# Combine weights of the experts: spread over the partitions by DRAM reads, and down products four steps late

### Which function is being tuned?

```python
x = hidden_states.reshape(-1, H)                       # 2048 tokens, H = 256
probs = softmax(x @ gate_weight.T)                     # 32 experts
top_vals, top_idx = top_k(probs, 8)
renorm = top_vals / sum(top_vals); cum = cumsum(renorm)
num_keep = minimum(sum(cum < 0.8) + 1, 8)              # experts kept per token
rw = top_vals * (arange(8) < num_keep); rw = rw / sum(rw)
combine = sum(one_hot(top_idx, 32) * rw[..., None], axis=1)
for e in range(32):                                    # dense: every expert, every token
    g, u = split(x @ gate_up_proj[e].T, 2)             # 96 values each
    acc += ((silu(g) * u) @ down_proj[e].T) * combine[:, e, None]
```

### Which lines change?

The pick products, their constant and the bf16 parts of the combine weights are gone. The combine weights are transposed in fp32, copied to SBUF and stored to a DRAM tensor; for each step two DMAs read the rows of the tile's experts back, broadcast over the partitions, into one of 12 `share` buffers of 128 x 512 fp32 (256 KB). `hid` multiplies by that buffer, two steps after `gated`, which has three buffers. Down products come four steps behind gate and up, and four steps of products stand ahead of the transposes of the combine weights. The first three `gated` operations stand between routing operations.

```diff
+LAG = 4
+        comb_scratch = nc.dram_tensor("comb_scratch", (EXPERTS, T), FP32).ap()
-        pick = tmp("pick", [96, TILES, 128], BF16)
+        share = tmp("share", [128, STEPS, BLK])
-        PREP_STEPS = (3, 4, 6, 7, 9, 10)
+        PREP_STEPS = (3, 5, 6, 8, 9, 10)
...
+            def store_comb(tt):
+                ...
+                sp.dma_start(comb_scratch[:, at], comb_T[:, at]).then_inc(comb_stored[tt], 16)
+            def load_shares(p, i):
+                tt, c = divmod(i, TILES)
+                if p == 0:
+                    sp.wait_ge(comb_stored[tt], 16)
+                else:
+                    sp.wait_ge(hid_done, (p - 1) * STEPS + i + 1)
+                for tile, rows, e, _ in SEGMENTS:
+                    if tile == c:
+                        sp.dma_start(share[rows[0]:rows[1], i, :],
+                                     comb_scratch[4 * p + e:4 * p + e + 1, BLK * tt:BLK * tt + BLK].broadcast_to([rows[1] - rows[0], BLK])
+                                     ).then_inc(share_loaded[i], 16)
...
+            for p in range(PERIODS):
+                for i in range(STEPS):
+                    load_shares(p, i)
+                if p + 2 < PERIODS:
+                    load_weights(p + 2, p + 2)
...
-                    if rs >= 1:
-                        high(s - 1, rs - 1, 0)
+                    if rs >= 3:
+                        high(s - 3, rs - 3, 0)
...
+            def weigh(s, rs, p):
+                dve.wait_ge(gated_done, s + 1)
+                hold(dve, share_loaded[rs % STEPS], p * 32 + 32)
+                if rs >= 2:
+                    dve.wait_ge(hid_lo_done, s - 1)
+                nc.vector.tensor_tensor(hid[:, rs % 2, :], gated[:, rs % 3, :], share[:, rs % STEPS, :], ALU.mult).then_inc(hid_done, 1)
...
             def period(p, rp, weight):
                 for i in range(STEPS):
-                    if i % 3 == 2 and rs >= 3:
-                        accumulate(*q)
+                    if i % 3 == 1 and rs >= LAG + 3:
+                        accumulate(*((p, (i - 7) // 3) if i >= 7 else (p - 1, (i + 5) // 3)))
-                    nc.vector.tensor_tensor(gated[:], bank(2 + rs % 2), silu_g[:, rs % 2, :], ALU.mult).then_inc(gated_done, 1)
+                    if rs >= 3:
+                        gate(s, rs)
                     if weight is not None:
-                        nf4_step(weight, (rp - 1) * STEPS + i, False)
-                    dve.wait_ge(ce_ready, s + 1)
+                        nf4_step(weight, (rp - 1) * STEPS + i - 1, False)
                     if rs >= 2:
-                    nc.vector.tensor_tensor(hid[:, rs % 2, :], bank(4), gated[:], ALU.mult).then_inc(hid_done, 1)
+                        weigh(s - 2, rs - 2, p if i >= 2 else p - 1)
...
-                    if rs >= 2:
+                    if rs >= LAG:
                         products(s, rs)
...
-                        project_down(s - 2, rs - 2)
-                    combine_rows(s, rs, slot)
+                        project_down(s - LAG, rs - LAG)
```

More of the change, by code:

```diff
@@ L23 @@
 BLOCKS = B * S // BLK
+STEPS = TILES * BLOCKS
 GROUPS, PER_GROUP = 8, 2
@@ L181, in program, with entry_sb @@
         phase = ctx.enter_context(ExitStack())
-        XN4 = tmp("XN4", [128, 2, 4, D])
         XT_hi = tmp("XT_hi", [128, 2, T], FP32R)
         XT_lo = tmp("XT_lo", [128, 2, T], FP32R)
[L185 to L194, removed]
+        entry = ctx.enter_context(ExitStack())
+        def entry_sb(name, shape, dt=FP32):
+            return entry.enter_context(nc.sbuf_tensor(name, shape, dt))
+        XN4 = entry_sb("XN4", [128, 2, 4, D])
+        gate_nat = entry_sb("gate_nat", [EXPERTS, D])
+        gate_hi = entry_sb("gate_hi", [128, 2, 128], FP32R)
+        gate_lo = entry_sb("gate_lo", [128, 2, 128], FP32R)
+        logits_T = entry_sb("logits_T", [EXPERTS, 2, BLK])
+        probs_r = entry_sb("probs_r", [128, B, EXPERTS])
+        route_a = entry_sb("route_a", [128, B, EXPERTS])
+        route_s = entry_sb("route_s", [128, B])
+        top = entry_sb("top", [128, B, TOP_K])
+        cum = entry_sb("cum", [128, B, TOP_K])
+        kept = entry_sb("kept", [128, B, TOP_K])
         wanted = cum
-        comb_parts = tmp("comb_parts", [128, B, 3, EXPERTS], BF16)
-        comb_T = tmp("comb_T", [96, T], BF16)
-        comb_4 = tmp("comb_4", [96, 2, T], BF16)
-        pick = tmp("pick", [96, TILES, 128], BF16)
+        entry.close()
+        share = tmp("share", [128, STEPS, BLK])
         raw_gu = tmp("raw_gu", [128, 2, 2, TILES, D])
@@ L206, in program @@
         silu_g = tmp("silu_g", [128, 2, BLK])
-        gated = tmp("gated", [128, BLK])
+        gated = tmp("gated", [128, 3, BLK])
         hid = tmp("hid", [128, 2, BLK])
+        entry = ctx.enter_context(ExitStack())
+        comb_T = entry_sb("comb_T", [EXPERTS, T])
+        entry.close()
         hid_hi = tmp("hid_hi", [128, 3, BLK], FP32R)
@@ L277, in program @@
         norm_step = sem("norm_step"); norm_done = sem("norm_done")
-        gate_loaded = sem("gate_loaded"); raw_loaded = sem("raw_loaded"); comb_loaded = sem("comb_loaded")
+        gate_loaded = sem("gate_loaded"); raw_loaded = sem("raw_loaded"); share_loaded = [sem(f"share_loaded{i}") for i in range(STEPS)]
         moe_consts = sem("moe_consts")
@@ L283, in program @@
         route_step = sem("route_step"); route_exp = sem("route_exp"); route_in = sem("route_in"); comb_split = sem("comb_split")
-        comb_psum = sem("comb_psum"); comb_read = sem("comb_read")
+        comb_psum = sem("comb_psum"); comb_read_act = sem("comb_read_act"); comb_read_dve = sem("comb_read_dve")
+        comb_stored = [sem(f"comb_stored{i}") for i in range(BLOCKS)]
         w_psum = sem("w_psum"); w_hi = sem("w_hi"); w_lo = sem("w_lo")
-        gate_ready = sem("gate_ready"); up_ready = sem("up_ready"); ce_ready = sem("ce_ready")
+        gate_ready = sem("gate_ready"); up_ready = sem("up_ready");
         silu_done = sem("silu_done"); gated_done = sem("gated_done"); hid_done = sem("hid_done")
@@ L382, in program @@
         S2, S3 = 2 * B, 3 * B
-        STEPS = TILES * BLOCKS
         ACC_ALL = 2 * PERIODS * BLOCKS + 2
-        BACK = {6: (0,), 8: (1,), 9: (2,), 11: (3,), None: range(4, B // 2)}
+        BACK = {8: (0,), 9: (1,), 11: (2,), None: range(4, B // 2)}
         def back_bank(pair):
-            return 0 if pair > 4 and pair % 2 else 5
+            return 4 + pair % 2
         LOOP0 = range(1, 4)
@@ L494, in load_weights @@
                                  down_cols(down, p)[128 * k:128 * k + 128]).then_inc(raw_loaded, 16)
[L496 to L504, removed]
+            def store_comb(tt):
+                if tt % 2 == 0:
+                    sp.wait_ge(comb_read_act, tt // 2 + 1)
+                else:
+                    sp.wait_ge(comb_read_dve, tt // 2 + 1)
+                at = slice(BLK * tt, BLK * tt + BLK)
+                sp.dma_start(comb_scratch[:, at], comb_T[:, at]).then_inc(comb_stored[tt], 16)
[3 more added lines that the diff above has]
+                    sp.wait_ge(comb_stored[tt], 16)
+                else:
+                    sp.wait_ge(hid_done, (p - 1) * STEPS + i + 1)
[4 more added lines that the diff above has]
+                                     ).then_inc(share_loaded[i], 16)
             load_weights(0, 0)
             load_weights(1, 1)
[L508 to L514, removed]
+            for tt in range(BLOCKS):
+                store_comb(tt)
+            for p in range(PERIODS):
[3 more added lines that the diff above has]
+                    load_weights(p + 2, p + 2)
             for i in range(3):
@@ L649, in _ @@
             rstd_of(12, 4, B + 16, 7)
[L650 to L661, removed]
             nc.gpsimd.memset(acc[:], 0.0).then_inc(acc_done, 2)
@@ L937, in period @@
                     nc.scalar.activation(silu_g[:, rs % 2, :], bank(rs % 2), ACT.Silu).then_inc(silu_done, 1)
-                    if rs >= 1:
-                        high(s - 1, rs - 1, 0)
+                    if rs == 3:
+                        for tt in (0, 2):
+                            act.wait_ge(comb_psum, tt + 1)
+                            nc.scalar.copy(comb_T[:, BLK * tt:BLK * tt + BLK], psum[0:EXPERTS, 4 + tt, :]).then_inc(comb_read_act, 1)
+                    if rs >= 3:
+                        high(s - 3, rs - 3, 0)
                     if i in PREP_STEPS and rp + 1 < PERIODS:
@@ L950, in _ @@
             period(PERIODS - 1, PERIODS - 1)
-            high(PERIODS * STEPS - 1, PERIODS * STEPS - 1, 0)
+            for r in (3, 2, 1):
+                high(PERIODS * STEPS - r, PERIODS * STEPS - r, 0)
             def heads_of(v):
@@ L1232, in over, with gate @@
                 return v.unsqueeze(2).to_broadcast([128, B, n])
+            def gate(s, rs):
+                dve.wait_ge(silu_done, s + 1)
+                dve.wait_ge(up_ready, s + 1)
+                if rs >= 3:
+                    dve.wait_ge(hid_done, s - 2)
```

(69 more changed lines are left out.)

### Where does the old version spend its time?

The page is one execution under the profiler, slowest core; times in us unless marked ns, Lnnn a source line. Parts: engine busy times, 40 slices in busy tenths (PEclk is TensorE's granted clock), DMA queues, the critical chain, the costliest instruction groups (busy, mean ns, idle before and its releaser), DMA issues. The chain is left out here.

```text
span 1102.8 us, 18310 instructions
## 1 busy us (share of the span) xinstructions
PE 938.3 (85%) x6113; PEld 663.6 (60%) x6135; DVE 747.4 (68%) x1319; ACT 420.9 (38%) x685; POOL 367.1 (33%) x483
## 2 busy tenths in 40 slices
PE   4589999998866499999999999999994387877997
PEld 3255555555544377777777777767773255545775
DVE  6568788888765647886588648874366478875554
ACT  4055665665463132223222222223223034425453
POOL 7634454453143122222322222222238224313000
PEclk9589999999979699999999999999996699999999
DMA  6423443443012101010101001010005998950001
GB/s 181 97 50 80 86 80 77 85 88 73 14 34 56 45 1 46 1 46 1 46 0 25 19 16 28 7 34 0 1 1 136 96 100 93 99 61 2 15 24 39
DMA packets 61183, 54.65 MB, mean 50 GB/s; under 512 B 17726, under 2 KB 58974, under 8 KB 59586
## 3 DMA queue, kind: packets, MB, share of 16 engines
q1 hardware_dynamic: 57234, 51.37, 25.9%
q10 hardware_dynamic: 3888, 2.49, 1.1%
HBM read 30.85 MB, written 9.47 MB: 37 GB/s over the span
## 5 line engine op out<-in xcount | busy, mean ns | idle before, releaser
L672 POOL TENSOR_TENSOR hid_lo<-hid,hid_hi 128x512 fp32r<-128x512 f32 x96 | 125.7, 1310 | 360.7 <-ACT hid_hi L929 360.7
L1094 DVE TENSOR_REDUCE row_max<-psum 128x2 f32<-128x512 f32 x256 | 160.2, 683 | 36.7 <-PE psum L1559 36.1
L1668 PE MATMUL psum<-XT_hi,wgu_hi 128*128 128x512 f32 x384 | 165.6, 431 | 0.0
L1669 PE MATMUL psum<-XT_lo,wgu_hi 128*128 128x512 f32 x384 | 152.3, 397 | 0.0
L1670 PE MATMUL psum<-XT_hi,wgu_lo 128*128 128x512 f32 x384 | 152.2, 396 | 0.0
L860 ACT ACTIVATE probs<-psum 128x1024 f32<-128x1024 f32 x128 | 124.4, 1022 | 64.5 <-PE psum L1587 55.9
L937 ACT ACTIVATE silu_g<-psum 128x512 f32<-128x512 f32 x96 | 57.6, 600 | 229.4 <-PE psum L1670 229.2
L1323 DVE TENSOR_TENSOR gated<-psum,silu_g 128x512 f32<-128x512 f32 x96 | 66.1, 688 | 90.7 <-PE psum L1670 69.7
L1559 PE MATMUL psum<-Kst,Qst 96*128 96x256 bf16 x512 | 94.5, 292 | 15.3 <-DMA Kst<-st_scratch 10.4
L1330 DVE TENSOR_TENSOR hid<-psum,gated 128x512 f32<-128x512 f32 x96 | 66.3, 691 | 59.8 <-PE psum L1755 42.2
L1587 PE MATMUL psum<-Qst,Kst 128*128 128x256 bf16 x512 | 81.9, 286 | 20.6 <-DMA Qst<-max_rows 17.8
(11 more groups left out here) (289 smaller groups left out, 1725.3 us busy)
## 6 DMA issues: line engine op xcount, KB each, us to landing
st_scratch<-parts SPq DMA_DIRECT2D x16, 384.0 KB, 4.5
Kst<-st_scratch SPq DMA_DIRECT2D x96, 64.0 KB
Qg<-parts_g SPq DMA_DIRECT2D x48, 128.0 KB, 6.4
Kg<-parts_g SPq DMA_DIRECT2D x48, 128.0 KB, 6.9
Qst<-st_scratch SPq DMA_DIRECT2D x16, 192.0 KB
raw_gu<-_L_ffn_gate_up_proj_dram SPq DMA_DIRECT2D x32, 96.0 KB, 2.0
raw_d<-in_L_ffn_down_proj_dram SPq DMA_DIRECT2D x16, 192.0 KB, 2.9
X<-in_x_dram SPq DMA_DIRECT2D x4, 512.0 KB, 4.7
```

Source lines behind the costliest of these rows:

```text
L672: nc.gpsimd.tensor_tensor(hid_lo[:, rs % 3, :], hid[:, rs % 2, :], hid_hi[:, rs % 3, :].bitcast(FP32), ALU.subtract).then_inc(hid_lo_done, 1)
L1094: nc.vector.tensor_reduce(row_max[:, h, :], front_bank(n + h).rearrange("p (t m) -> p t m", t=2), AX.X, ALU.max).then_inc(front_used, 1)
L1668: mm(out_ap, w_hi_ap, m_hi, start=first, stop=False)
L1669: mm(out_ap, w_hi_ap, m_lo, start=False, stop=False)
```

### How fast was the old version?

| | before |
|---|---|
| time, median of 3 | 1108.06 us (1108.05 to 1109.61) |
| profiled execution: time | 1104.62 us |
| profiled execution: span of the core | 1102.8 us |
| mean granted TensorE clock | 0.938 |
| TensorE products, busy | 938.3 us (85%) |
| VectorE, busy | 747.4 us (68%) |
| ScalarE, busy | 420.9 us (38%) |
| GpSimd, busy | 367.1 us (33%) |

### What did the forecast say?

The prediction took TensorE to set the pace in the experts' steps. Its sum was 22 - 4 + 3.5, some 21 to 22 us less: 1086 us, with 1077 to 1096 eight times in ten.

### What happened to the run time?

Change in run time: -2.8%.

The changed kernel takes 1078.52 us (median of 4 runs, 1075.79 to 1080.86) against 1108.05 us before: ratio 0.9724, 95% interval 0.9699 to 0.975. The profiled executions differ by as much: spans of 1102.8 and 1074.0 us, 28.8 us.

The account below looks back on a forecast made before the run.

Parts of the forecast that it names:

- the first term: Experts' steps on TensorE: each removed pick product shortens its step by its place; 96 times 0.23 is 22 us gained.
- a loss that was expected: First down product of a block: TensorE's wait for VectorE's sum grows, about 18 times 0.23, 4 us lost.
- The start gains 3.5 us: Routing, ahead of the first `hid`: two more steps of products fit, 5.5 us, less 2 us for DRAM.
- the way through DRAM costs 2 us of it: At the start: the way through DRAM takes longer than the copies before, estimated to cost 2 us.
- The tail is even: End of the expert stage: taken as even, neither gain nor loss in the sum.
- The rival, broadcast reads of 256 KB a step that can't keep up: Experts' steps: each waits 0.5 us for its share, 48 us against 22 gained, about 1134 us; chance of slower 0.06.

### Why was the prediction right?

The time fell inside the range, and the first term was right; the rest of the sum was not. The main cause of the 29.5 us is the pick products: with 84 of the 96 taken out of the kernel before, and no tile moved, the time fell from 1107.56 to 1088.9 us and the expert stage (first gate product to last down product) by 18.7 us. The time came out 7.5 us below the forecast because a loss that was expected did not come, the start gained more, and an effect that was in no term of the sum, the place of the weights, added 4 to 5 us; a longer tail took 3.7 us back. With the weights moved off their place it was 1083.2 and 1083.4 us, which lies in the range too: the unforeseen effect is not what made the forecast hold.

1. *Each pick takes one place of 0.23 us on TensorE (the distance from one product's start to the next), 96 make 22 us.* Right. The 84 picks measured 0.222 us each; 96 at that price are 21.3 us. On the timeline of the changed kernel the next gate product now follows the last down product in one place:

```profile
608.15 0.40 PE L1693 MATMUL psum<-hid_hi,wd_lo 128*128 128x512 f32 x1
608.38 0.39 PE L1691 MATMUL psum<-XT_hi,wgu_hi 128*128 128x512 f32 x1
```

2. *Some 4 us are lost because TensorE's wait for VectorE's sum over periods grows by each pick's place.* Wrong, and this step failed most plainly: TensorE waited 12.7 us before, 12.5 us with the picks taken out, and 12.3 us in the steps of the changed kernel (15.2 us in all, less one wait of 2.9 us ahead of the last three steps' down products). The prediction held VectorE's way to the sum for fixed. But `hid` itself had waited for the pick, 42.2 us in 45 waits before and 9.6 us in 10 with 84 picks out, so that VectorE got time back ahead of the sum too. That this is why the wait did not grow is argued from these waits and the order of work; no run parts it off.

3. *The start gains 3.5 us: two more steps of products fit into the routing (5.5 us), and the way through DRAM costs 2 us of it.* Right in its mechanism, too small. From the first product to the first one after the routing TensorE took 24.3 us before and 22.4 us after, with two more steps done in it. From the transposes of the combine weights to the first `hid` it took 5.7 us before (368.37 to 374.08) and 7.9 us after (366.53 to 374.42): the way through DRAM is 2.2 us longer, close to the 2 us that the prediction put down without a row for it. But the prediction left out the four operations ahead of the transposes that split the weights into bf16 parts, 2.3 us, which go; and of the way through DRAM only the 0.77 us wait below reaches TensorE, the rest lies beside the fifth step's products. Kernel before, the first of the four operations, the transposes and the first `hid`:

```profile
365.98 0.43 DVE L1277 CAST comb_parts<-probs_r 128x512 bf16<-128x512 f32 x1
...
368.37 1.94 PE L1781 MATMUL psum<-ident_b,comb_parts 128*96 128x128 bf16 x16 [11.95 <-DVE comb_parts L1280]
...
374.08 0.69 DVE L1330 TENSOR_TENSOR hid<-psum,gated 128x512 f32<-128x512 f32 x1
```

The chain on the timeline of the changed kernel, from the last routing operation to the first down product's inputs:

```profile
365.78 0.69 DVE L1308 TENSOR_TENSOR probs_r<-probs_r,route_s 128x512 f32<-128x512 f32 x1
366.53 3.60 PE L1794 MATMUL psum<-ident,probs_r 128*32 128x128 f32 x16 [5.66 <-DVE probs_r L1308]
...
368.20 2.97 SPq L512 DMA_DIRECT2D comb_scratch<-comb_T  x4
...
371.68 0.78 PE L1691 MATMUL psum<-XT_hi,wgu_hi 128*128 128x512 f32 x1
...
374.42 0.69 DVE L1262 TENSOR_TENSOR hid<-gated,share 128x512 f32<-128x512 f32 x1 [3.58 <-DMA share<-comb_scratch]
...
375.15 0.62 ACT L938 CAST hid_hi<-hid 128x512 fp32r<-128x512 f32 x1 [5.27 <-DVE hid L1262]
...
377.28 0.47 PE L1691 MATMUL psum<-hid_hi,wd_hi 128*128 128x512 f32 x1 [0.77 <-POOL hid_lo L681]
```

The first `hid` waits 3.58 us for its share, the first down product 0.77 us for what follows from it. 1.9 us, plus 24 places of 0.23 us, less 0.8 us make the start some 6.6 us better, by these rows; no run took the start by itself.

4. *The tail is even.* Wrong: from the last down product to the next sublayer it took 13.1 us before and 16.7 us after. On VectorE the last block's sum now stands behind two pairs of rows that are brought back after the last down product. TensorE's last transposes of the stage wait for it, and so does GpSimd, which then clears and fills the next sublayer's tiles; TensorE's first transpose there waits for the last of these, `floor`, in both kernels (7.37 us before, 8.42 us after). Timeline of the changed kernel, TensorE with the wait, then VectorE with the sum, then GpSimd:

```profile
794.27 1.04 PE L1768 MATMUL psum<-ident,acc 128*128 128x128 f32 x8
800.39 1.97 PE L1768 MATMUL psum<-ident,acc 128*128 128x128 f32 x8 [5.08 <-DVE acc L1320]
```

```profile
799.07 1.27 DVE L1320 TENSOR_TENSOR acc<-psum,acc 128x512 f32<-128x512 f32 x2
```

```profile
800.40 0.52 POOL L694 MEMSET mask_qk<- 128x512 bf16 x1 [4.93 <-DVE acc L1320]
...
810.49 0.19 POOL L721 TENSOR_SCALAR_AFFINE_SELECT floor<-floor 128x1 f32<-128x1 f32 x1
```

Before, that sum came 0.4 us after the last down product's start (829.29 and 828.87 us), now 5.0 us after it (799.07 and 794.04 us).

5. *Not in the sum at all: each remaining product follows the one before it 4 ns sooner.* With 192 unused bytes ahead of the weights, which put their start within 256 bytes at 128 instead of 192, the distance from product to product fell from 0.2325 to 0.2286 us in the kernel before without picks, and its time from 1088.9 to 1084.9 us. Moving the split weights by 64 or 128 bytes in the changed kernel, where they start at 128, put the distance back to 0.232 us and the time up from 1078.5 to 1083.2 and 1083.4 us. That is 4 to 5 us of the 29.5, from a side effect of which tiles were dropped.

6. *The rival, broadcast reads of 256 KB a step that can't keep up.* It did not happen: after the start no `hid` waited for its share (3.8 us in two waits in all, 3.58 of them by the first `hid`).

In the expert stage of the profiled executions, 33.5 us less: 18.7 us are 84 picks, and the place of the weights is 4.5 us in the kernel before without picks and 5.4 or 6.0 us in the changed kernel with the weights moved, each by a run. The other 9 to 10 us hold the 12 picks of the first period (2.7 us at the measured price) and the start (6.6 us by its rows); these two no run shows. The tail took 3.7 us back. The 2.4 us by which the rest of the program is longer (263.2 against 260.8 us) are not the change's: in the four variants of the kernel before that were run, none with the change in it, the same stretch took 263.1 to 264.3 us.

### What carries over to other kernels?

Where one engine issues without a gap, a small product that waits for nothing still costs its full place, 0.22 us here. DMA reads that were asked for many steps ahead took over its work without a wait after the start; `hid` became slower by them, which cost nothing here. When a change drops or adds tiles, compare the distance between starts of identical products in both traces, ahead of anything that the change reorders: a part of the gain may be the place of tiles in SBUF. Here 192 unused bytes gave 4 us without the change, in the kernel before with the picks taken out; with the picks in, 192 bytes were not tried. When work moves to a later step, look at what waits for the end of the stage: here the last sum came 4.6 us later behind the work put in front of it, and 3.7 us of that were lost.

### What did the runs show of the hardware?

The start of the split weights within 256 bytes set the distance of 512-column products: about 0.2285 us at 128, where the streamed XT starts too, 0.2315 to 0.2326 us at 0 or 192 (starts worked out from the program; whether the absolute start counts or the one against XT is open). The Trainium skill's page "SBUF — State Buffer" says in its section on operand start alignment that an operand must start at a multiple of its element size, and that this is about legality, not speed. All starts here are legal by it; the runs show that speed can differ.

`hid` became slower although it reads no PSUM any more: 0.69 us before, 0.83 us on average after. It now has two inputs in SBUF, and where it overlaps with GpSimd's `hid_lo` it takes longer. Over the 96 of them in the trace: 50 without overlap averaged 0.68 us, one with 0.1 us of overlap took 0.68 us, 43 with 0.3 to 0.5 us of overlap averaged 0.98 us, two with 0.9 us 1.46 us. One of the 43, GpSimd and VectorE on the timeline of the changed kernel:

```profile
705.97 1.29 POOL L681 TENSOR_TENSOR hid_lo<-hid,hid_hi 128x512 fp32r<-128x512 f32 x1 [3.86 <-ACT hid_hi L938]
```

```profile
706.20 0.69 DVE L1254 TENSOR_TENSOR gated<-psum,silu_g 128x512 f32<-128x512 f32 x1 [1.59 <-PE psum L1693]
706.81 1.00 DVE L1262 TENSOR_TENSOR hid<-gated,share 128x512 f32<-128x512 f32 x1
```

`hid` ends 0.55 us after `hid_lo` does (707.81 and 707.26 us), and so it does in all 45 cases with 0.3 us of overlap or more, however early it started; meanwhile `gated`, with one input in PSUM, runs beside it at 0.69 us. The same page of the Trainium skill says, in its section on the two sides of SBUF, that a VectorE operation with two SBUF inputs and a GpSimd operation that reads SBUF take turns at a shared port pair, and that the later one waits until the earlier one ends. These rows agree in that the end of `hid_lo` sets the end of `hid`. Why 0.55 us follow that end, and not the 0.68 us of a `hid` alone, no run shows. In this kernel the cost stayed hidden: TensorE's wait for the sum did not grow in the steps.
